# The second projection of a two-layer attention kernel, written out for 32 pairs of tiles in five phases

### What is the reference?

```python
def _cosine(q, k, v):
    qn = q / jnp.linalg.norm(q, axis=-1, keepdims=True)
    kn = k / jnp.linalg.norm(k, axis=-1, keepdims=True)
    logits = jnp.einsum('bne,bme->bnm', qn, kn)
    return jnp.einsum('bnm,bme->bne', jax.nn.softmax(logits, axis=-1), v)
...
# _sdp: q.k / sqrt(E); _l1: -sum|q - k|; _l2: -sqrt(sum (q - k)^2)
q = jnp.einsum('bnd,hde->bhne', x, Wq) + bq[None, :, None, :]
k = jnp.einsum('bnd,hde->bhne', x, Wk) + bk[None, :, None, :]
v = jnp.einsum('bnd,hde->bhne', x, Wv) + bv[None, :, None, :]
outs = [fn(q[:, h], k[:, h], v[:, h]) for h, fn in enumerate(_HEAD_FNS)]
return jnp.concatenate(outs, axis=-1)
...
x = _L0_conv_ref(x, ...)
t = _to_tokens(x)
t = t + _L1_attn_ref(_ln_t(t), ...)
t = t + _L1_ffn_ref(_ln_t(t), ...)
```

### What does the change do?

The loop with registers becomes straight code for all 32 pairs, and the two phases become five: in one turn an engine works on steps of pairs k + 2 down to k - 3, in the order given to `turns`. The steps of the two tiles of a pair become one instruction where they can. Buffers are per pair, two deep, three deep for the split forms, v, ks and last, and four deep for the loads. ScalarE makes the scaled forms that need no norm (six steps per tile on DVE before, six for the pair now). A pair's transposed parts are stored by one transfer, as is its part of `ks`; v still goes by tile. Semaphores count per buffer instead of in one sum. The projection's PSUM tile stays one set for a pair, as does the one for the turned parts.

```diff
@@ project1 @@
-    PAIRS1 = MT // 2
+    NP = MT // 2
...
-        x_sb = a.sb("x", [P, 2, D])
-        raw = a.sb("raw", [P, 2, 2, H, E])
-        forms = a.sb("forms", [P, 2, 2, PH, E])
-        split = a.sb("split", [P, 2, 3 * PH, 2, E], F32R)
-        last = a.sb("last", [P, 2, E + 2])
-        ks_sb = a.sb("ks", [P, 2, KS])
-        v_full = a.sb("v_full", [P, 2, H, E])
-        v_sb = a.sb("v", [P, 2, H, 2, E], F32R)
-        sT_sb = a.sb("sT", [P, 2, 3 * PH, P], F32R)
-        lT_sb = a.sb("lT", [E + 2, 2, P])
+        x_sb = a.sb("x", [P, 4, 2, D])
+        raw = a.sb("raw", [P, 2, 2 * 2, H, E])
+        forms = a.sb("forms", [P, 2, 2, 2, PH, E])
+        split = a.sb("split", [P, 3, 2, 3 * PH, 2, E], F32R)
+        last = a.sb("last", [P, 3, 2, E + 2])
+        ks_sb = a.sb("ks", [P, 3, 2, KS])
+        v_full = a.sb("v_full", [P, 3, 2 * H, E])
+        v_sb = a.sb("v", [P, 3, 2 * H, 2, E], F32R)
+        sT_sb = a.sb("sT", [P, 2, 3 * PH, 2, P], F32R)
+        lT_sb = a.sb("lT", [E + 2, 2, 2, P])
...
-        def pipelined(eng, early, late):
-            early(0)
-            with eng.Fori(0, PAIRS1 - 1) as k:
-                early(k + 1)
-                late(k)
-            late(PAIRS1 - 1)
+        def turns(*steps):
+            for k in range(-2, NP + 3):
+                for step, lag in steps:
+                    if 0 <= k - lag < NP:
+                        step(k - lag)
...
-            sp.dma_start(w_sb[:, :, :], wqkv.rearrange("(c p) m -> p c m", p=P)).then_inc(const_in, 16)
-            sp.dma_start(b_sb[:, :], bqkv.partition_broadcast(P)).then_inc(const_in, 16)
-            sp.dma_start(share_sb[:, :], share.partition_broadcast(P)).then_inc(const_in, 16)
-            with sp.Fori(0, PAIRS1) as k:
-                for par in range(2):
-                    g = 2 * k + par
-                    sp.wait_ge(n_ready, g + 1)
-                    sp.dma_start(x_sb[:, par, :], t1[bass.ds(g * P, P), :]).then_inc(x_in[par], 16)
+            for k in range(NP):
+                if k >= 4:
+                    sp.wait_ge(n_ready, k - 3)
+                sp.dma_start(x_sb[:, k % 4, :, :], x_tiles[:, 2 * k:2 * k + 2, :]).then_inc(x_in[k % 4], 16)
+                if k == 0:
+                    sp.dma_start(w_sb[:, :, :], wqkv.rearrange("(c p) m -> p c m", p=P)).then_inc(const_in, 16)
+                    sp.dma_start(b_sb[:, :], bqkv.partition_broadcast(P)).then_inc(const_in, 16)
+                    sp.dma_start(share_sb[:, :], share.partition_broadcast(P)).then_inc(const_in, 16)
         @block.gpsimd
         def _(pool):
-            pool.sem_inc(kv_free, 1)
-            def store(k, after_first):
-                def tile(par):
-                    return bass.ds((2 * k + par) * P, P)
-                if after_first:
-                    pool.wait_ge(stored, 16 * 8 * k)
-                pool.sem_inc(parts_free, 1)
-                for par in range(2):
-                    pool.wait_ge(split_ready, 2 + 2 * k + par + 1)
-                    pool.dma_start(ks[tile(par), :], ks_sb[:, par, :]).then_inc(stored, 16)
-                    pool.dma_start(v_rows[tile(par), :, :], v_sb.bitcast(F32)[:, par, :, :, :]).then_inc(stored, 16)
-                pool.wait_ge(stored, 16 * (8 * k + 4))
-                pool.sem_inc(kv_free, 1)
-                for par in range(2):
-                    pool.wait_ge(sT_copied, 1 + 2 * k + par + 1)
-                    pool.dma_start(part_blocks[:, :, tile(par)], sT_sb.bitcast(F32)[:, par, :, :]).then_inc(stored, 16)
-                    pool.dma_start(rows2[:, tile(par)], lT_sb[:, par, :]).then_inc(stored, 16)
-            store(0, False)
-            with pool.Fori(0, PAIRS1 - 1) as k:
-                store(k + 1, True)
-            pool.wait_ge(stored, 16 * 8 * PAIRS1)
+            for k in range(NP):
+                s = k % 3
+                pool.wait_ge(split_ready, k + 1)
+                pool.dma_start(ks_tiles[:, 2 * k:2 * k + 2, :], ks_sb[:, s, :, :]).then_inc(kv_out[s], 16)
+                for t in range(2):
+                    pool.dma_start(v_rows[(2 * k + t) * P:(2 * k + t + 1) * P, :, :],
+                                   v_sb.bitcast(F32)[:, s, t * H:(t + 1) * H, :, :]).then_inc(kv_out[s], 16)
+                pool.wait_ge(sT_copied, 2 * k + 2)
+                tokens = slice(2 * k * P, 2 * (k + 1) * P)
+                pool.dma_start(part_blocks[:, :, tokens], sT_sb.bitcast(F32)[:, k % 2, :, :, :]).then_inc(parts_out[k % 2], 16)
+                pool.dma_start(rows2[:, tokens], lT_sb[:, k % 2, :, :]).then_inc(parts_out[k % 2], 16)
+            for s in range(3):
+                pool.wait_ge(kv_out[s], 48 * len(range(s, NP, 3)))
+            for s in range(2):
+                pool.wait_ge(parts_out[s], 32 * (NP // 2))
...
+            def turn_normal(k):
+                pe.wait_ge(n_ready, k + 1)
+                if k:
+                    pe.wait_ge(nT_copied, k)
+                for t in range(2):
+                    for c in range(DC):
+                        mm = pe.transpose(nT_ps[:, t, c * P:(c + 1) * P], n_sb[:, k % 2, t, c * P:(c + 1) * P], ident[:, :])
+                mm.then_inc(nT_ready, 1)
             def project(k):
-                for par in range(2):
-                    g = 2 * k + par
-                    pe.wait_ge(n_ready, 2 + g + 1)
-                    if par == 0:
-                        pe.wait_ge(nT_copied, k + 1)
-                    for c in range(DC):
-                        mm = pe.transpose(nT_ps[:, par, c * P:(c + 1) * P], n_sb[:, par, c * P:(c + 1) * P],
-                                          ident[:, :])
-                mm.then_inc(nT_ready, 1)
-                for par in range(2):
-                    g = 2 * k + par
-                    if par == 0:
-                        pe.wait_ge(nT_copied, 1 + k + 1)
-                    pe.wait_ge(raw_ready, g + 1)
+                if k == 0:
+                    pe.wait_ge(const_in, CONST)
+                pe.wait_ge(nT_copied, k + 1)
+                if k:
+                    pe.wait_ge(raw_ready, k)
+                for t in range(2):
                     for at, n in ((0, BANK), (BANK, 3 * HE - BANK)):
                         for c in range(DC):
-                            mm = pe.matmul(p_ps[:, par, at:at + n], nT_sb[:, par, c, :], w_sb[:, c, at:at + n],
+                            mm = pe.matmul(p_ps[:, t, at:at + n], nT_sb[:, k % 2, t, c, :], w_sb[:, c, at:at + n],
                                            start=c == 0, stop=c == DC - 1)
-                    mm.then_inc(p_ready, 1)
-            def turn(k):
-                for par in range(2):
-                    g = 2 * k + par
-                    pe.wait_ge(split_ready, 2 + g + 1)
-                    pe.wait_ge(sT_copied, g + 1)
-                    for m in range(3 * PH):
-                        pe.transpose(sT_ps[:, m * P:(m + 1) * P], split.bitcast(F32)[:, par, m, :, :], ident[:, :])
-                    pe.transpose(sT_ps[0:E + 2, LAST:LAST + P], last[:, par, :], ident[:, :]).then_inc(sT_ready, 1)
-            pipelined(pe, project, turn)
+                mm.then_inc(p_ready, 1)
+            def turn_split(k, t):
+                pe.wait_ge(split_ready, k + 1)
+                if 2 * k + t:
+                    pe.wait_ge(sT_copied, 2 * k + t)
+                for m in range(3 * PH):
+                    pe.transpose(sT_ps[:, m * P:(m + 1) * P], split.bitcast(F32)[:, k % 3, t, m, :, :], ident[:, :])
+                pe.transpose(sT_ps[0:E + 2, LAST:LAST + P], last[:, k % 3, t, :], ident[:, :]).then_inc(sT_ready, 1)
+            def turn_first(k):
+                turn_split(k, 0)
+            def turn_second(k):
+                turn_split(k, 1)
+            turns((turn_first, 3), (turn_normal, -1), (turn_second, 3), (project, -1))
...
+            def root(k):
+                act.wait_ge(var_ready, k + 1)
+                if k >= 2:
+                    act.wait_ge(rstd_ready, k - 1)
+                act.activation(std[:, k % 2, :], mean_var[:, k % 2, :, 1], ACT.Sqrt, bias=eps[:, :]).then_inc(std_ready, 1)
+            def take_normal(k):
                 act.wait_ge(nT_ready, k + 1)
+                if k >= 2:
+                    act.wait_ge(p_ready, k - 1)
+                act.copy(nT_sb[:, k % 2, :, :, :], nT_ps[:, :, :]).then_inc(nT_copied, 1)
+            def norms(k):
+                act.wait_ge(norm2_ready, k + 1)
+                if k >= 2:
+                    act.wait_ge(rnorm_ready, k - 1)
+                act.activation(norm[:, k % 2, :, :], norm2[:, k % 2, :, :], ACT.Sqrt).then_inc(norm_ready, 1)
+            def scaled(k):
+                s = k % 3
+                q, kk = raw[:, k % 2, Q:4:2, :, :], raw[:, k % 2, K:4:2, :, :]
+                f = forms[:, k % 2, :, :, :, :]
+                act.wait_ge(raw_ready, k + 1)
+                if k >= 2:
+                    act.wait_ge(split_ready, k - 1)
+                act.mul(f[:, :, Q, 0, :], q[:, :, SDP, :], float(E) ** -0.5)
```

(236 more changed lines are left out.)

36 lines of the change are left out of this document (1 added, 35 removed).

### What did one profiled run look like?

One profiled execution on the slowest core, in us unless ns is written; L12 is line 12 of the kernel. 1 busy time (PEld: TensorE's weight loads), 2 busy tenths in 40 slices (PEclk: granted clock), 3 DMA queues, 4 the chain that ended last, 5 costly groups with the idle time before them and its releaser, 6 DMA issues. The chain is left out here.

```text
span 14314.1 us, 277919 instructions
## 1 busy us (share of the span) xinstructions
PE 13033.7 (91%) x97380; PEld 11643.6 (81%) x97380; DVE 11889.2 (83%) x14221; ACT 11304.6 (79%) x12963; POOL 8527.8 (60%) x6165
## 2 busy tenths in 40 slices
PE   8999759999999999999999999999999887889774
PEld 6878439999999999999999999999888666778643
DVE  3444569999999999999999999999888888978642
ACT  3323339999999999999999999999877777889611
POOL 0000249999999999999999999999600000000055
PEclk9999879999999999999999999999999999999877
DMA  3010351331331332232223313313200105400245
GB/s 101 16 34 15 108 142 35 105 103 33 110 98 58 90 94 86 68 89 90 67 84 95 89 57 99 108 34 103 71 23 10 42 12 222 172 25 25 64 146 169
DMA packets 1126355, 1142.63 MB, mean 80 GB/s; under 512 B 120976, under 2 KB 994128, under 8 KB 1117232
## 3 DMA queue, kind: packets, MB, share of 16 engines
q1 hardware_dynamic: 1023200, 775.89, 17.8%
q0 software_dynamic: 70736, 233.28, 5.5%
q10 hardware_dynamic: 31744, 125.83, 2.7%
HBM read 726.23 MB, written 408.62 MB: 79 GB/s over the span
## 5 line engine op out<-in xcount | busy, mean ns | idle before, releaser
L1852 ACT ACTIVATE distances_diff<-distances_aq,distances_aks 128x1024 f32<-128x1024 f32 x7680 | 8029.9, 1262 | 253.5 <-PE distances_d_ps L1809 141.1
L1809 PE MATMUL distances_d_ps<-ident,distances_diff 128*128 128x128 f32 x61440 | 7237.9, 276 | 237.4 <-DVE distances_d L1923 94.3
L1809 PEld LDWEIGHTS distances_d_ps<-ident,distances_diff 128*128 128x128 f32 x61440 | 6718.8, 142 | 689.8 <-ACT distances_diff L1852 436.7
L1756 POOL TENSOR_TENSOR distances_p_acc<-distances_p_acc,distances_p_max 128x1024 f32<-128x1024 f32 x2048 | 4890.3, 2388 | 49.1 <-POOL distances_p_acc L1756 0.9
L1888 DVE SCALAR_TENSOR_TENSOR distances_m_ps<-distances_fq,distances_dks,distances_m_ps 128x1024 f32<-128x1024 f32 x2560 | 3283.2, 1282 | 9.3 <-DMA distances_fq<-rows 6.8
L1888 DVE SCALAR_TENSOR_TENSOR distances_m_ps<-distances_bq,distances_dks,distances_m_ps 128x1024 f32<-128x1024 f32 x2560 | 3281.6, 1282 | 10.1 <-DMA distances_bq<-rows 7.7
L1751 POOL TENSOR_SCALAR distances_p_max<-distances_pq,distances_pks 128x1024 f32<-128x1024 f32 x2048 | 2281.2, 1120 | 0.0
L739 POOL DMA_DIRECT2D attended<-l_o x64 | 45.6, 712 | 1564.7 <-DVE l_o L937 1520.3
L419 PE MATMUL attend_o_ps<-attend_v,attend_t 128*128 128x256 f32 x4096 | 957.6, 380 | 0.0
L915 DVE TENSOR_TENSOR l_t<-l_t_ps,l_t 128x512 fp32r<-128x512 f32 x1024 | 690.2, 687 | 210.4 <-ACT l_t L968 202.9
L419 PEld LDWEIGHTS attend_o_ps<-attend_v,attend_t 128*128 128x128 f32 x4096 | 749.4, 191 | 86.7
(11 more groups left out here) (262 smaller groups left out, 16044.4 us busy)
## 6 DMA issues: line engine op xcount, KB each, us to landing
dist<-distances_d SPq DMA_DIRECT2D x512, 512.0 KB, 3.7
distances_d<-dist SPq DMA_DIRECT2D x256, 512.0 KB, 5.0
l_s<-dist SPq DMA_DIRECT2D x32, 4096.0 KB, 12.2
distances_aq<-rows ACTq DMA_DIRECT2D x48, 2048.0 KB, 13.4
distances_fq<-rows SPq DMA_DIRECT2D x32, 1536.0 KB, 12.9
distances_bq<-rows SPq DMA_DIRECT2D x32, 1536.0 KB, 15.0
distances_pq<-rows POOLq DMA_DIRECT2D x16, 2560.0 KB, 19.6
parts<-project_sT POOLq DMA_DIRECT2D x64, 576.0 KB, 4.4
```

Source lines behind the costliest of these rows:

```text
L1756: pool.tensor_tensor(p_acc[:, u, :], p_acc[:, u, :], p_max[:, n % 3, :], ALU.add).then_inc(sum_done, 1)
L1809: mm = pe.matmul(d_ps[:, par, t * P:(t + 1) * P], src[:, t * P:(t + 1) * P], ident[:, :], is_transpose=True, start=start and t * P % BANK ...
L1852: act.activation(diff[:, (N_SCALAR * t + n) % TURN, :], aq_sb[:, n, :], ACT.Abs, bias=aks_sb[:, half, t, n:n + 1], scale=0.5).then_inc(abs ...
```

### What were the times without the change?

| what | before |
|---|---|
| median of three runs | 14308.01 us |
| the profiled execution's own time | 14315.68 us |
| its span in the trace | 14314.1 us |
| mean granted clock of TensorE | 0.96 |
| busy over the span: PE, DVE, ACT, POOL | 13033.7, 11889.2, 11304.6, 8527.8 us |
| first load of the changed stage issued | at 1496.02 us |
| first load of the next stage issued | at 2030.41 us |

### What did the forecast say?

The second projection was taken as bound by latency between engines, none full. 32 x (15.8 - 10.3) = 176 us, less about 18 us of filling and emptying, gives 158 us saved: 14150 us, likely 14115 to 14205.

### What happened to the run time?

Faster: a run takes 1.3% less time than it did.

The changed kernel takes 14120.69 us in the median of four runs (14107.08 to 14131.6), against 14308.22 us before, there also over four runs; the ratio is 0.9869 with a 95% interval of 0.9852 to 0.9886. That is 187.5 us less. The profiled execution took 14131.6 us and has a span of 14130.0 us.

A forecast was written before the change was run, and what follows sets the result against it.

The forecast's parts named there:

- The stage was limited by waits between engines, not by any engine: Second projection, about 534 us: no engine fills the 15.8 us turn of a pair; the rest is latency.
- Two waits of DVE, 4.7 us a turn, should nearly vanish: Second projection: DVE's 3.9 us before the reciprocal and 0.8 us before the low halves nearly go, with five pairs per turn.
- DVE's work falls from 10.8 to 9.2 us, ScalarE's rises to 7 us: Second projection, per pair: DVE left near 9.2 us of work, ScalarE about 7 us, from 5.8 us.
- The moved steps: Twelve scaling steps per pair, six per tile, go from DVE to ScalarE and free about 1.2 us of DVE.
- the wider instructions: One instruction for a pair instead of two frees about 0.6 us more of DVE, an estimate.
- A turn of 10.3 us: Second projection, per pair: a 9 to 10 us loop plus some waiting between engines, down from 15.8 us.
- The alternation of projection and additions: PE's 16 matmuls, 6.8 to 8.3 us, alternate with DVE's additions, some 2 us, on one PSUM set: 9 to 10 us.
- a risk at its upper end: Upper end of the range: a turn of 12 us, with PE's clock low or ScalarE late.
- 18 us for filling and emptying, by two more turns: Second projection's loop: two more turns of filling and emptying cost about 18 us, taken off the 176 us gain.
- Rival: waits that line up, a turn of 16.8 us and 14360 us: Waits inside a turn, normalising to high halves, follow one another: 32 us and the filling more; slower had chance 0.02.
- The rest of the kernel stays as it is: Around the second projection: the whole 158 us saving is on the path, as the stage stands between two that wait.

### Why was the prediction right in sign and size, and which term was off?

The forecast was 14150 us, 158 us less than before; the measured median is 14120.69 us, 187.5 us less and inside the range.

- **The stage was limited by waits between engines, not by any engine.** Right, and it is the main cause of the gain: steps of five pairs lie in one turn of VectorE and of ScalarE, so that a step finds its input made in an earlier turn. With all else of the change in place but the old two phases, a turn took 16.04 us and the stage 541.1 us, no gain at all against 534.4 us; with three phases 11.74 us and 406.5 us; with five 8.88 us and 328.8 us. The second condition is that the stores no longer wait for each other: with five phases and the stores again one behind another the stage took 433.1 us, 104 us more.
- **Two waits of DVE, 4.7 us a turn, should nearly vanish.** Right: 3.9 us for the root became 0.7 us, and the 0.8 us ahead of the low halves are gone. What the argument did not see is that they can't be taken one at a time. With only ScalarE's roots put ahead of its copies in the old loop, the first wait went, but the stage fell by 41 us and not by the 125 us that 3.9 us in each of 32 turns amount to: DVE then waited 2.7 us a turn for the old count of landed stores.
- **DVE's work falls from 10.8 to 9.2 us, ScalarE's rises to 7 us.** Too high, both: measured are 8.1 and 6.4 us. The moved steps were put at 1.2 us and took 1.0 us when they were put back on DVE; the wider instructions were put at 0.6 us and account for the other 1.7 us. By itself less work on DVE gave nothing: with two phases and 8.6 us of work on DVE the kernel took 14338.62 us. But a turn can't be shorter than DVE's work in it, so that 8.88 us were out of reach with the old 10.8 us; by that estimate 60 us of the stage's gain needed the lighter DVE as well, which no run tested. Of it the scaling steps are measured: back on DVE, the stage grew by 12.7 us.
- **A turn of 10.3 us.** This term was mis-sized: measured are 8.88 us. The alternation of projection and additions was put at 9 to 10 us, with the 16 matmuls at the 6.8 to 8.3 us that they took at a mean granted clock of 0.79. In the changed stage PE is busy 89% of the time, the granted clock is 1.00, and they take 5.3 us; the additions, 1.9 us, lie beside the turning and copying of another pair's first tile. Instead of that pair of steps another chain closes the turn: TensorE turns a tile, ScalarE copies it out, TensorE turns the second and projects, 7.9 us of PE and 1.05 us of waiting for that copy (1.4 us before). Two errors met in this term. All of PE's work, 11.1 us a turn before, does not fit into the 10.3 us of the forecast unless the clock rises, and the forecast named the clock only as a risk at its upper end. Its chain held too little of PE's work and was priced at too low a clock. That the term came out near is in part luck.
- **18 us for filling and emptying, by two more turns.** The loop has four turns more, 37 instead of 33, and they cost less: outside the 31 turns the stage before has 534.4 - 488.3 = 46.1 us, the one after 328.8 - 275.2 = 53.6 us, 7.5 us more.
- **Rival: waits that line up, a turn of 16.8 us and 14360 us.** It did not come with five phases. It is close to what the changed instructions do in two phases, 16.04 us a turn.
- **The rest of the kernel stays as it is.** It nearly did. The stage gave 205.6 us, the profiled span 184.1 us: in the profiled run the L2 attention, the same instructions, took 916 us at a granted clock of 0.98 instead of 895 us at 0.99. It took 895 us again when the scaling steps were back on DVE, but 917 us with the stores one behind another, and 899 to 904 us in the old kernel written out and with two or three phases; what makes it vary stays open.

So the errors partly cancelled: the stage gave 48 us more than forecast, 37 us by its shorter turns and 10.5 us by cheaper filling, and in the profiled run a later stage took some 20 us back.

The Trainium skill, "PSUM — Partial Sum Buffer", section "Engine vs sequencer instructions", says that the queues of ScalarE and VectorE are strictly first in, first out. The trace before agrees: the two roots, 0.48 us together, had their input at 1700.0 us and started at 1705.92 us, behind the copies of two tiles of 1.4 us each, and DVE stood still for 4.17 us until the first was there.

The Trainium skill, "DMA: Bandwidth & Descriptors", section "Rules for kernel authors", advises to issue a DMA early and wait on its semaphore late. This case agrees: with each group of stores waited for before the next one was issued, 9.3 us of landings in a turn of 13.1 us, the stage was 104 us longer.

### What carries over to other kernels?

Where no engine is full in a loop, look at the waits and ask for each whether its input could have been made a turn earlier; write the steps with a lag each, and give each buffer as many copies as its lag asks for. One removed wait can give back much less than its length, where the next chain, here the count of landed stores, is only a little shorter. Wider instructions and work moved to another engine pay only where that engine sets the turn: the same changes gave nothing at two phases. They still lower the floor for a deeper loop, and each engine's work in a turn should be held against the turn that is forecast: here 10.8 us of DVE and 11.1 us of PE against 8.88 us. When a turn gets denser, price TensorE's part at both clocks, as its matmuls may then run at the higher one.

### What did the runs show of the hardware?

The granted clock was higher where the turns were shorter. From 1600 to 1780 us it was 0.77 with two phases (PE busy 125.14 us), 0.83 in the old loop with the roots ahead (126.96 us), 0.91 with five phases and the stores one behind another (133.97 us), 0.99 with three phases (131.83 us) and 1.00 with five (159.73 us). Neither PE's busy time nor its longest single stand (3.1, 3.7, 3.6, 1.5 and 1.0 us, in this order) puts these five in order by itself.

A mean of 0.77 mixes two levels. With two phases it was 0.50 (1.2 GHz) from 1646 to 1652 us and 1.00 (2.4 GHz) from 1653 to 1655 us. It fell while PE stood still for 2.84 us ahead of the normalised tokens, and it rose in the middle of the projection that followed, whose 16 matmuls took 6.84 us; at 1.00 throughout they took 5.33 us. So in the loop with few phases the work behind that wait ran in part at the lower clock. How much of the gain from two phases to three is the shorter waiting and how much the clock is not parted by these runs.

At a DMA share of 0.75 and 237 GB/s the transfers landed later than at 0.46 and 136 GB/s, a store of v in a median of 4.8 instead of 2.8 us, and nothing waited for it any more.

A later stage with unchanged instructions varied by 18 to 23 us from kernel to kernel (the L2 attention from 894 to 917 us, the dot-product attention 779 or 797 us). Against such drift a change in one stage is better judged by that stage's own length in the trace.
